# Window attention on one core: 7x7 blocks permuted on GpSimd, rows ordered in the attended copy, x parts one half strip further ahead

**Profiler page.** How to read it: one execution, slowest core, us unless ns; L and a number is a source line. 1 busy time by engine, 2 the same in 40 slices (tenths; PEclk the granted TensorE clock), 3 DMA queues, 4 the chain that set the end, 5 groups by cost and what they waited for, 6 DMA issues and landing times.

```text
span 2494.9 us, 139413 instructions
## 1 busy us (share of the span) xinstructions
PE 2333.3 (94%) x57351; PEld 1763.6 (71%) x57351; DVE 1976.6 (79%) x4342; ACT 1942.9 (78%) x3077; POOL 1662.3 (67%) x1546
## 2 busy tenths in 40 slices
PE   0499999999999999999999999999999999999998
PEld 0377767777677776777767777777767777777776
DVE  8878887888878888788887888878887788766666
ACT  0488877888778887888878887788877888788886
POOL 1367766776666776777766776667766777677775
PEclk9999999999999999999999999999999999999999
DMA  9667767666667776677766676667767677444452
GB/s 341 246 236 266 270 233 270 246 264 262 242 258 265 260 264 242 255 265 270 267 236 260 260 265 258 246 257 270 266 236 266 244 263 270 159 176 180 180 179 104
DMA packets 110780, 611.25 MB, mean 245 GB/s; under 512 B 13089, under 2 KB 13409, under 8 KB 110689
## 3 DMA queue, kind: packets, MB, share of 16 engines
q1 hardware_dynamic: 110688, 610.42, 65.5%
HBM read 404.85 MB, written 205.52 MB: 245 GB/s over the span
## 4 chain that ended last, share of the span: by engine, by line
PE 69%; issue 15%; POOL 10%; DVE 3%; ACT 2%; POOLq 0%; SPq 0%; DVEq 0%; ACTq 0%; DMA 0%
PE qk_ps L670 18%; PE y_ps L750 13%; PE v_ps L670 13%; PE pt_ps L678 9%; PE qk_ps L736 8%; PE sc_ps L718 8%; POOL xl L272 7%; POOL xh L278 3%; DVE moments L369 1%; ACT xn L581 1%; ACT prob L594 1%; DVE stats L467 0%; DVE os L420 0%; POOL pnorm L285 0%; ACT qk L590 0%
## 5 line engine op out<-in xcount | busy, mean ns | idle before, releaser
L285 POOL TENSOR_TENSOR pnorm<-prob,rinv 128x392 f32<-128x392 f32 x512 | 433.4, 846 | 740.2 <-DVE rinv L409 740.2
L272 POOL TENSOR_TENSOR xl<-xn,xh 128x784 f16<-128x784 f32 x512 | 835.5, 1632 | 2.1 <-ACT xn L581 1.9
L420 DVE SCALAR_TENSOR_TENSOR os<-y_ps,bias,xs 128x392 f32<-128x392 f32 x1024 | 628.8, 614 | 23.6 <-PE y_ps L750 23.1
L390 DVE TENSOR_REDUCE smax<-sc_ps 128x8 f32<-128x392 f32 x512 | 289.4, 565 | 386.6 <-PE sc_ps L718 373.0
L358 DVE BATCH_NORM_STATS2 stats<-st 128x392 f32 (+1 forms) x992 | 544.1, 558 | 4.6 <-DMA st<-x_dram 4.4
L590 ACT ACTIVATE qk<-qk_ps 128x784 f32<-128x784 f32 x512 | 422.3, 825 | 150.0 <-PE qk_ps L670 135.2
L581 ACT ACTIVATE xn<-xs,gn 128x784 f32<-128x784 f32 x435 | 477.2, 1097 | 64.0 <-issue 64.0
L750 PE MATMUL y_ps<-ot,woT 64*128 64x224 f32 (+1 forms) x4096 | 509.7, 366 | 0.9 <-DVE os L420 0.9
L278 POOL CAST xh<-xn 128x784 f16<-128x784 f32 x512 | 439.5, 858 | 79.8 <-ACT xn L581 79.8
L670 PEld LDWEIGHTS v_ps<-w_hi,xh 128*128 128x128 f16 x4096 | 357.9, 98 | 165.9 <-issue 165.9
L616 ACT ACTIVATE ot<-qk_ps 128x392 f32<-128x392 f32 x512 | 257.1, 502 | 274.1 <-PE qk_ps L736 274.1
(11 more groups left out here) (78 smaller groups left out, 3180.6 us busy)
## 6 DMA issues: line engine op xcount, KB each, us to landing
xs<-x_dram SPq DMA_DIRECT2D x256, 784.0 KB, 5.4
out_dram<-os SPq DMA_DIRECT2D x256, 784.0 KB, 3.7
st<-x_dram SPq DMA_DIRECT2D x248, 784.0 KB, 6.7
id_sb<-ident_dram SPq DMA_DIRECT2D x1, 64.0 KB, 4.0
wo_sb<-wo_dram SPq DMA_DIRECT2D x2, 32.0 KB, 3.5
wq_sb<-wq_dram SPq DMA_DIRECT2D x1, 32.0 KB, 5.5
wk_sb<-wk_dram SPq DMA_DIRECT2D x1, 32.0 KB, 5.0
wv_sb<-wv_dram SPq DMA_DIRECT2D x1, 32.0 KB, 4.6
```

Of the source, the lines that this page charges most:

```text
L272: nc.gpsimd.tensor_tensor(xl[j][:, w, 0:TOK], xn[j][:, w, :], xh[j][:, w, 0:TOK], ALU.subtract).then_inc(xl_ready, 1)
L285: nc.gpsimd.tensor_tensor(pnorm[n % 2][:, :, 0:TOK], prob[n % 2][:, :, :], rinv[n % 2][:, :].unsqueeze(2).to_broadcast([P, PAIRS, TOK]), A ...
L390: nc.vector.tensor_reduce(smax[:, :], scores(), AX.X, ALU.max).then_inc(mqk_done, 1)
L420: nc.vector.scalar_tensor_tensor(po, y_ps[h][:, 0:QCOL].rearrange("p (i c) -> p i c", i=WIN), bias[:, :], px, ALU.add, ALU.add).then_inc(y ...
```

**Timings so far.**

- median of three runs: 2494.2 us
- profiled execution: 2496.73 us, span 2494.9 us
- busy PE / VectorE / ScalarE / GpSimd: 2333.3 / 1976.6 / 1942.9 / 1662.3 us
- mean granted TensorE clock: 0.992 of full speed
- chain that ended last: PE 69%, issue 15%, POOL 10%, DVE 3%, ACT 2%

**Task.**

```python
def _L0_conv_ref(x, wq, wk, wv, wo, bn_gamma, bn_beta, bn_mean, bn_var):
    ...
    Q = _conv1x1(xp, wq)
    K = _conv1x1(xp, wk)
    V = _conv1x1(xp, wv)
    mid = Q.shape[1]
    scale = mid ** (-0.5)
    ...
    Qw, Kw, Vw = (to_win(Q), to_win(K), to_win(V))
    attn = jax.nn.softmax(jnp.einsum('nqc,nkc->nqk', Qw, Kw) * scale, axis=-1)
    ow = jnp.einsum('nqk,nkc->nqc', attn, Vw)
    ...
    y = _conv1x1(ow, wo)
    inv = bn_gamma / jnp.sqrt(bn_var + BN_EPS)
    return y * inv[None, :, None, None] + (bn_beta - bn_mean * inv)[None, :, None, None]
...
x = x + _L0_conv_ref(_gn(x), ...)
```

**Change tried.** The low part is made for octet k+10 and the normalisation for k+12. GpSimd writes the 16 windows of an octet to other slots: window 4q+d goes to slot 4d+q. The projections read two adjacent slots at a time in four places, and the values pick their pairs from the new slots. The attended sum writes its four 49-column blocks 128 columns apart in PSUM. The attended copy writes ot as rows of pixels, in runs of seven, where it wrote whole windows of 49; the output matrix, which read ot in runs of seven, in chunks of 4 and 3 rows, reads two contiguous halves of 196 columns.

```diff
-SPLIT_LEAD = 9
-XN_LEAD = 11
+SPLIT_LEAD = 10
+XN_LEAD = 12
...
+            def windows(tile, w):
+                return tile[:, w, :].rearrange("p (q d) t -> p q d t", d=HALF)
+
+            def slots(tile, w):
+                return tile[:, w, 0:TOK].rearrange("p (d q) t -> p q d t", d=HALF)
...
-                nc.gpsimd.tensor_tensor(xl[j][:, w, 0:TOK], xn[j][:, w, :], xh[j][:, w, 0:TOK],
+                nc.gpsimd.tensor_tensor(slots(xl[j], w), windows(xn[j], w), slots(xh[j], w),
                                         ALU.subtract).then_inc(xl_ready, 1)
...
-                nc.gpsimd.tensor_copy(xh[j][:, w, 0:TOK], xn[j][:, w, :]).then_inc(xh_ready, 1)
+                nc.gpsimd.tensor_copy(slots(xh[j], w), windows(xn[j], w)).then_inc(xh_ready, 1)
...
-                nc.scalar.activation(ot[n % 2][:, :].rearrange("p (d a t) -> p a d t", d=HALF, a=2),
-                                     qk_ps[:, :, 0:HALF * TOK].rearrange("p a (d t) -> p a d t", t=TOK),
+
+                nc.scalar.activation(ot[n % 2][:, :].rearrange("p (i w j) -> p w i j", i=WIN, j=WIN),
+                                     qk_ps[:, :, :].rearrange("p a (d t) -> p (a d) t", t=P)[:, :, 0:TOK].rearrange(
+                                         "p w (i j) -> p w i j", j=WIN),
                                      ACT.Copy).then_inc(o_copied, 1)
...
-                x = [[part[j][:, w + QW * h:w + QW * (h + 1), 0:TOK] for part in (xh, xl)] for h in range(2)]
+                x = [[part[j][:, w:w + OW, 0:TOK].rearrange("p (d h a) t -> p h d a t", h=2, a=2)[:, h]
+                      for part in (xh, xl)] for h in range(2)]
                 for r in range(2):
-                    outs = [qk_ps[MID * h:MID * (h + 1), r, 0:QCOL].rearrange("p (w t) -> p w t", t=TOK)
+                    outs = [qk_ps[MID * h:MID * (h + 1), r, 0:QCOL].rearrange("p (d a t) -> p d a t", a=2, t=TOK)
                             for h in range(2)]
...
-                    pair = [part[j][:, w + 2 * b:w + 2 * b + 2, :].rearrange("p w t -> p (w t)") for part in (xh, xl)]
+                    slot = w + 4 * (b % HALF) + 2 * (b // HALF)
+                    pair = [part[j][:, slot:slot + 2, :].rearrange("p w t -> p (w t)") for part in (xh, xl)]
...
-                            last = nc.tensor.matmul(qk_ps[PAD * h:PAD * (h + 1), a, d * TOK:(d + 1) * TOK],
+                            last = nc.tensor.matmul(qk_ps[PAD * h:PAD * (h + 1), a, P * d:P * d + TOK],
...
-                chunks = ((0, 4), (4, WIN))
-                for c, (i, e) in enumerate(chunks):
+                half = QCOL // 2
+                for c in range(2):
                     for h in range(2):
...
-                        last = nc.tensor.matmul(y_ps[h][:, i * QW * WIN:e * QW * WIN].rearrange(
-                                                    "p (i w j) -> p i w j", w=QW, j=WIN), woT[rows, :],
-                                                ot[n % 2][rows, :].rearrange("p (w i j) -> p i w j", i=WIN,
-                                                                             j=WIN)[:, i:e], start=True, stop=True)
+                        last = nc.tensor.matmul(y_ps[h][:, c * half:(c + 1) * half], woT[rows, :],
+                                                ot[n % 2][rows, c * half:(c + 1) * half], start=True, stop=True)
```

**Predicted.** The prediction took TensorE to bound the stage, with ScalarE almost as full. It summed 24 us of waits and 50 us of output matmuls to 74 us, cut to about 69 by ScalarE: 2425 us, 2350 to 2488 in 8 of 10 cases.

**Effect.** New time over old: 0.9729, so faster.

The kernel after the change takes 2425.74 us (2424.53 to 2426.58, four runs), beside 2493.19 us before: a ratio of 0.9729, with a 95% interval of 0.9712 to 0.9746. That is 67.5 us less, and the forecast time of 2425 us was met. How it is made up was forecast less well.

A forecast was written before the change was run, and what follows sets the result against it.

The forecast's parts named there:

- 24 us for the lead: TensorE's waits for the low part: of 94.6 us, 70.8 us (taken as the start fill) stay; the longer lead removes 24 us.
- 8% of the output matmuls, about 50 us: Output matmuls on TensorE: without short runs 1.71 ns a column instead of 1.87, saving about 50 of 595 us.
- TensorE bounds this stage: In the stage's timeline TensorE's work follows wall to wall; an octet takes 4.51 us between starts of the scores.
- 24 + 50: Whole kernel: 24 us of waits plus 50 us of output matmuls give 74 us, cut to about 69 us by ScalarE.
- the second term: The about 50 us expected from the output matmuls on TensorE reading without short runs, all on the path.
- ScalarE has room for the longer copy: Attended copy on ScalarE: runs of seven cost about 0.05 us, at most 0.14, of 0.19 us to spare an octet.
- The 5 us that the sum took off: Total saving: ScalarE's shrinking spare time, leaving 72 us that can be won, cuts 74 us to about 69 us.
- Its path to a slower kernel: Attended copy on ScalarE: runs of seven cost 0.28 us, 0.09 us an octet over its room, 46 us: 2540 us; slower 0.14.
- almost as full: ScalarE, beside TensorE in this stage, was said to run almost as full as TensorE.
- GpSimd's permuted passes cost the same: GpSimd's permuted writes keep runs of 49 and should cost the same as before.

**Why the time was right and its parts were not.**

**The main cause.** Before, an octet (a half strip of 16 windows) could not be shorter than half of a loop over two octets: scores, softmax, the normalised probabilities on GpSimd, the low float16 part of x behind them in GpSimd's order, the projection, and the next scores. One turn in the timeline took 8.98 us, 4.49 us an octet, and the projection started within 0.3 us of the low part's end in 85% of the octets. Making the low part one octet further ahead opens it: the same links then span three octets, some 3 us each (an estimate, 8.98 / 3). With the two leads of the diff changed alone the kernel took 2450.3 us where the kernel before took 2494.87 us: 44.6 us, the larger part of the 67.5 us. The low part's lead alone gives nearly all of this (2453.88 us beside 2493.37 us), the normalisation's alone nothing (2499.23 us). Some 25 us come from the contiguous reads of the output matrix: with them in place of reads in runs of seven, and leads and slots as changed, 2424.74 us in place of 2449.96 us.

**"24 us for the lead": too small.** The step that failed was to size the lead by the idle time that TensorE's matmuls show ahead of the projection. With the leads alone that idle time did fall by 24.1 us, but busy time fell by 18.3 us too, with the same matmuls at the same durations. Modelled ends of earlier matmuls covered part of the waits and counted them as work; together that is 42.4 of 44.6 us. The starts show it: before, the transposes of the probabilities that start at 1206.30 end by the model at 1206.96, after the projection behind them has started (1206.91), so no idle time stands there although the projection came 0.05 us after its low part. From the transposes' start to the projection's start TensorE took 0.688 us on average before and 0.593 us with the two leads, 48 us over 509 octets. The Trainium skill (Perfetto Trace Analysis, section Identifying the Most-Contended Engine) says that TensorE's matmul busy share is not a good measure of how close a kernel is to its roofline, the least time that its work allows. This trace agrees: that share is 94% before and 94% after, while the time fell by 67.5 us.

**"8% of the output matmuls, about 50 us": too large.** The estimate took twice the price of an f16 column of the projection, 1.71 ns, as what a contiguous f32 read costs. Measured are 1.81 ns, down from 1.87. In contiguous chunks of the old sizes (224 and 168 columns) the matmuls' busy time fell by 26.1 us, 4.4%.

**"TensorE bounds this stage", and so "24 + 50" as a sum: the parts do not add.** With the layout alone, leads put back, the kernel took 2493.88 us beside 2494.87 us: the output matmuls were as short as after the whole change (354 ns), and the time went into waits for the low part, 48 us in the body instead of 24 us. The chain that ended last was 41% GpSimd, 40% time without a visible wait (issue) and 12% TensorE. The saving on TensorE counts only once the loop is open. The prediction saw a wait where there was a bound, the loop, that would have eaten the second term had the lead not come with it.

**"ScalarE has room for the longer copy": held.** The attended copy grew by 27 ns, and by 32 ns beside the kernel with the row order alone put back (497 ns), less than the 50 ns expected. The time fell by 25.2 us of the 26.1 us that the matmuls lost, so ScalarE took hardly any back. The 5 us that the sum took off for it do not follow from the room that the prediction worked out: 72 us of room take 2 us off 74. Its path to a slower kernel charged 0.28 us, a difference for 784 elements, to a copy of 392 elements whose cost it had bounded at 0.14 us, less than the 0.19 us of room. ScalarE was not "almost as full" as TensorE either: 78% of the span beside 94%. But its wait for the projection ahead of the copy of q and k is down from 135.2 to 24.3 us, and all its idle time there from 150.0 to 77.1 us: less of that room is left.

**"GpSimd's permuted passes cost the same": held,** with 1630 and 856 ns beside 1632 and 858 ns.

So the total came within 1 us by luck: one term was about 20 us too small, the other about 25 us too large, and 5 us more were taken off for ScalarE.

**What to carry to other kernels.**

Before pricing a wait by its idle time, follow one item through all engines, look for slack between its links, and divide the length of a loop that has none by the steps that it spans: where that is no shorter than the busiest engine's own work, as here, shortening that engine brings nothing until the loop has another step. The order of work on one engine can put unrelated work on such a loop, as GpSimd's low part sat behind the softmax here, and a lead of one more step, where the buffers are there, takes it off. And test parts one at a time in both directions: the layout alone showed nothing, though its contiguous reads are worth 25 us behind the lead.

**What the runs showed that was not expected.**

A float32 moving operand read in runs of seven instead of contiguously cost TensorE only 1.87 instead of 1.81 ns a column, and moving the runs of seven to ScalarE's writes cost 27 to 32 ns on a copy of some 500 ns. GpSimd's writes to permuted slots in runs of 49 cost nothing (1630 beside 1632 ns for the low part).

With the leads alone TensorE's busy time changed by 18.3 us without any change in its matmuls. The idle time ahead of the projection was only a lower bound of the wait there: 24 us of some 48.
